# Gated cross-attention and mixture-of-experts block on one core: first step reordered on ScalarE and VectorE

**Profiler page.** The page is one execution under the profiler, slowest core; times in us unless marked ns, Lnnn a source line. Parts: engine busy times, 40 slices in busy tenths (PEclk is TensorE's granted clock), DMA queues, the critical chain, the costliest instruction groups (busy, mean ns, idle before and its releaser), DMA issues.

```text
span 530.8 us, 11773 instructions
## 1 busy us (share of the span) xinstructions
PE 483.5 (91%) x3668; PEld 322.1 (61%) x3669; DVE 326.3 (61%) x763; ACT 184.8 (35%) x370; POOL 240.1 (45%) x302
## 2 busy tenths in 40 slices
PE   7986889999989899977879999999999999999980
PEld 6563658585858585845456666666666666666640
DVE  2587899898989898873744444444444444444440
ACT  2686555656565656432411111111111111111110
POOL 1102225252525252460426655566556665566651
PEclk9998999999999999989799999999999999999995
DMA  8992366878685767688534554444444444444442
GB/s 272 409 406 75 112 202 144 206 135 212 140 217 153 203 114 203 137 119 129 169 101 61 84 88 89 80 79 79 81 82 87 86 85 89 83 79 79 79 84 35
DMA packets 39996, 71.20 MB, mean 134 GB/s; under 512 B 11104, under 2 KB 11360, under 8 KB 39456
## 3 DMA queue, kind: packets, MB, share of 16 engines
q1 hardware_dynamic: 30048, 49.82, 36.1%
q0 software_dynamic: 9920, 21.01, 22.5%
HBM read 47.31 MB, written 23.50 MB: 133 GB/s over the span
## 4 chain that ended last, share of the span: by engine, by line
PE 42%; DVE 27%; DMA 15%; issue 7%; ACT 5%; POOL 1%; POOLq 1%; SPq 0%; DVEq 0%; ACTq 0%
DMA out<-rows,add_rows 12%; PE d_ps L1407 9%; PE u_ps L1390 8%; PE g_ps L1390 8%; DVE wr L819 6%; PE u_ps L1258 4%; PE xt_ps L1384 2%; DVE rows L1158 2%; DMA stage<-wsrc 2%; PE g_ps L1258 2%; DVE mask L969 2%; DVE wr L928 2%; DVE stats_x L935 2%; DVE wr L914 2%; PE sim_ps L1398 2%
## 5 line engine op out<-in xcount | busy, mean ns | idle before, releaser
L531 POOL DMA_INDIRECT out<-rows,add_rows x39 | 62.3, 1598 | 67.8 <-DVE rows L1158 57.8
L1407 PE MATMUL d_ps<-wr,stage 128*128 x351 | 82.1, 379 | 1.0 <-DVE stage L870 1.0
L1390 PE MATMUL u_ps<-wr,slots_t 128*128 x468 | 82.5, 313 | 0.0
L1390 PE MATMUL g_ps<-wr,slots_t 128*128 x468 | 76.2, 313 | 2.3 <-DVE slots_t L1139 1.4
L1158 DVE TENSOR_SCALAR rows<-d_ps,meta,ffn_gate 128x512 f32<-128x512 f32 x39 | 31.6, 810 | 61.8 <-DMA out<-rows,add_rows 56.7
L1258 PE MATMUL u_ps<-ring,ws 128*128 128x256 f16 x480 | 59.1, 281 | 9.1 <-DVE act_h L844 5.4
L1390 PEld LDWEIGHTS g_ps<-wr,slots_t 128*128 128x128 f16 x468 | 45.6, 98 | 31.6 <-issue 4.1
L1258 PEld LDWEIGHTS u_ps<-ring,ws 128*128 128x128 f16 x480 | 47.4, 100 | 20.3 <-DVE act_h L844 5.7
L870 DVE COPY stage<-sim_ps 128x768 f16<-128x768 f16 x39 | 21.8, 558 | 60.4 <-PE sim_ps L1398 60.4
L1407 PEld LDWEIGHTS d_ps<-wr,stage 128*128 128x128 f16 x351 | 34.3, 98 | 37.2 <-issue 1.2
L496 POOL DMA_INDIRECT ring<-hid_d,gather_rows x41 | 41.4, 1011 | 33.4 <-POOL gather_rows L492 32.1
(11 more groups left out here) (194 smaller groups left out, 716.6 us busy)
## 6 DMA issues: line engine op xcount, KB each, us to landing
stage<-wsrc SPq DMA_DIRECT2D x64, 272.0 KB, 4.1
wr<-ssrc SPq DMA_DIRECT2D x4, 1088.0 KB, 17.6
wr<-xT SPq DMA_DIRECT2D x4, 1024.0 KB, 11.4
wr<-x SPq DMA_DIRECT2D x8, 512.0 KB, 6.8
x_d<-wr SPq DMA_DIRECT2D x16, 256.0 KB, 4.8
rows<-x_d SPq DMA_DIRECT2D x16, 256.0 KB
out<-rows SPq DMA_DIRECT2D x16, 256.0 KB, 4.3
hid_d<-wr SPq DMA_DIRECT2D x9, 256.0 KB, 3.8
```

The costliest lines, as they stand in the source:

```text
L531: pool.indirect_dma_start(out=out, out_offset=bass.IndirectOffsetOnAxis(add_rows[:, 1 - r:2 - r], 0), in_=rows[:, 1 - r, :], in_offset=Non ...
L1390: mm = pe.matmul(ps[:, 0:F], xs[:, a, c, :], w[:, b, at + c * F:at + (c + 1) * F], start=(c == 0 and i == 0), stop=(c == HC - 1 and i == 2))
L1407: mm = pe.matmul(d_ps[:, p, :], act_t[:, p, a, c, :], w[:, b, DOWN + c * H:DOWN + (c + 1) * H], start=(c == 0 and i == 0), stop=(c == FC - ...
```

**Old kernel.**

- median of 3 runs: 534.89 us (534.59 to 538.19)
- the profiled execution: 532.63 us, span 530.8 us
- granted TensorE clock, mean: 0.976 of full speed
- busy TensorE / VectorE / ScalarE / GpSimd: 91% / 61% / 35% / 45% of the span
- chain that ended last: TensorE / VectorE / DMA / ScalarE: 42% / 27% / 15% / 5% of the span

**Reference program.**

```python
def xattn(p, k_v, W_k, b_k, ln_gamma, ln_beta):          # p: normalized x, k_v: context
    kv  = k_v @ W_k.T + b_k
    out = einsum('bij,bjd->bid', p, kv)
    sim = einsum('bid,bjd->bij', out, kv) * 512 ** -0.5
    mu, var = mean(sim, -1), var(sim, -1)
    sim = (sim - mu) * rsqrt(var + 1e-6) * ln_gamma + ln_beta
    return softmax(sim, -1)

def ffn(x, ...):
    scores = softmax(x @ gate_weight.T)
    topk_w, topk_idx = top_k(scores, 2); topk_w = topk_w / sum(topk_w)
    y = sum over the 2 experts: topk_w * ((silu(x @ w_gate.T) * (x @ w_up.T)) @ w_down.T)
    return y + (silu(x @ sw_gate.T) * (x @ sw_up.T)) @ sw_down.T      # shared MLP

x = x + tanh(g_xattn) * xattn(layernorm(x), ctx, ...)
x = x + tanh(g_ffn) * ffn(layernorm(x), ...)
```

**Change tried.** On ScalarE the first tanh (`third_tanh(0, 0)`) and the copy of the last keys (`prep_keys(3)`) move from step 0, behind the first weight chunk, to places between the shared-weight chunks 3, 4 and 5, ahead of the second pair's exponential. On VectorE the first gate product (`third_gate(0, 0)`) moves ahead of `attention_top(1)` and the first hidden product (`third_hidden(0, 0)`) behind it, and in step 0 the moments of the second pair (`attention_var(1)`) follow directly on its addition, ahead of `weight_low(0)` and `shared_low(4)`. The instructions themselves and the later steps stay as they are.

```diff
@@ -672,9 +672,8 @@
             def step(m):
                 n, i, c = m + 1, STEP_FIRST[m], STEP_CHUNKS[m]
                 split_eighth(i)
-                third_tanh(m, 0)
-                if m == 0:
-                    prep_keys(3)
+                if m:
+                    third_tanh(m, 0)
                 for u in range(1, c - 4):
                     split_eighth(i + u)
                 norm(n)
@@ -722,8 +721,12 @@
             prep_kv(3)
             prep_xkv(2)
             square_sims(1)
-            for c in range(2, 6):
-                shared_high(c)
+            shared_high(2)
+            shared_high(3)
+            third_tanh(0, 0)
+            shared_high(4)
+            prep_keys(3)
+            shared_high(5)
             exp_sims(1)
             shared_high(6)
             shared_high(7)
@@ -1031,14 +1034,17 @@
             def step(m):
                 n, q, i, c = m + 1, m + 2, STEP_FIRST[m], STEP_CHUNKS[m]
                 attention_add(n)
-                third_gate(m, 0)
-                if m:
+                if m == 0:
+                    attention_var(n)
+                else:
+                    third_gate(m, 0)
                     half_low_half(m - 1)
                 weight_low(i)
                 if m == 0:
                     shared_low(4)
-                attention_var(n)
-                third_hidden(m, 0)
+                else:
+                    attention_var(n)
+                    third_hidden(m, 0)
                 attention_norm(n)
                 if m == 0:
                     shared_low(5)
@@ -1097,7 +1103,9 @@
             attention_scale(1)
             shared_low(2)
             attention_logits(1)
+            third_gate(0, 0)
             attention_top(1)
+            third_hidden(0, 0)
             shared_low(3)
             for m in range(NPAIR - 1):
                 step(m)
```

**Predicted.** The prediction took waits over ScalarE and VectorE at the first step's start to bound the kernel: 2.6 us off, 0.8 on, net 1.8, so 534.9 - 1.8 = 533.1 us, range 531.9 to 534.9.

**Effect.** The edit hardly moved the run time (-0.42%).

| | before | after |
|---|---|---|
| median | 535.36 us (532.97 to 538.19, 15 runs) | 533.45 us (531.87 to 535.27, 15 runs) |
| ratio to before | | 0.9958, 95% interval 0.9938 to 0.9977 |
| the profiled execution | span 530.8 us | span 532.5 us |

The changed kernel is about 2.2 us faster (0.42% of 535.36, by the interval 1.2 to 3.3 us; the medians differ by 1.91). The two profiled executions show the opposite, 532.5 after against 530.8 before: that of before (532.63 us) lay 2.7 us under its kernel's median, that of after (534.22 us) 0.8 us over its own. So one profile cannot judge a difference of this size as a whole; it has to be read stretch by stretch.

The account below looks back on a forecast made before the run.

Parts of the forecast that it names:

- the 1.8 us: Second pair's shift on VectorE: ready about 1.8 us sooner net, nearly all of it expected at the kernel's end.
- 1.15 wait for the tanh: VectorE, second pair's addition to shift: the wait for ScalarE's first tanh disappears, about 1.15 us (42.8 to 43.98).
- 0.69 gate: VectorE, second pair's addition to shift: the first gate product leaves this stretch, 0.69 us off.
- 0.6 hidden product: VectorE, second pair's addition to shift: the first hidden product leaves this stretch, about 0.6 us off.
- 0.2 wait for the root: VectorE before the shift: the 0.2 us wait for GpSimd's root is covered by weight and shared chunks following the moments.
- 0.8 us on before it: VectorE before the second pair's addition: gate and hidden product moved ahead make it reach the addition about 0.8 us later.
- The last keys: TensorE gets the last keys some 5 us sooner, freeing its queue; the normalization does not wait for them.
- Does it last?: Later steps to the end: loads, token turns and squares follow this normalization or VectorE's queue, so nearly all 1.8 us stays.
- The way to the other side: Weight chunk beside GpSimd's root slows from 0.64 to 1.64 us, exponential 0.8 late: 536.7 us; no separate chance given.

**Why the prediction was right.**

**The result.** Predicted were 533.1 us within 531.9 to 534.9, and a gain of about a third of a per cent. Measured were 533.45 us and a ratio of 0.9958 (0.9938 to 0.9977). The forecast took the 1.8 us from a median of 534.89; with more runs the median of before is 535.36, and the change is worth some 2.2 us. That the two absolute times lie so close is in part luck: measured a second time, the changed kernel had 530.91 us, under the range, with 533.54 before and again a ratio of 0.9958. The judgement rests on the ratio and on the stretch that was reordered.

**The main cause.** VectorE's order between the second pair's attention logits and its shift, the last value that ScalarE's normalization of that pair waits for: that stretch took 12.45 us before and 10.46 after, 1.99 us less, and two profiles of each kernel agree to 0.02 us. In it VectorE waited 1.15 us for the first tanh and then did a gate product, a weight chunk and a shared-weight chunk before it took the moments that the normalization needs. After, the moments come first, and the chunks run while GpSimd takes the root of the variance.

**The terms of the sum.** The prediction took 2.6 us off behind the addition of attention to the second pair (1.15 wait for the tanh, 0.69 gate, 0.6 hidden product, 0.2 wait for the root) and put 0.8 us on before it (gate ahead of the maximum, hidden product ahead of shared chunk 3). Measured were 2.73 off (7.57 to 4.84 us) and 0.74 on (4.88 to 5.62). The net of 1.99 against 1.8 is a small error in size, and no single term is off by more than 0.1.

**Which piece does it.** With the moments moved alone the stretch took 10.92 us: 1.53 of the 1.99 us. With the tanh, gate, hidden product and keys moved and the moments left in their old place it took 11.97, 0.48 less than before. With the keys' copy moved alone it took 12.45, nothing. The two parts, 1.53 and 0.48, add to 2.01, the whole. Tanh, gate and hidden product were not moved one by one, so the 0.48 is not divided further. The timed runs agree but are too coarse to divide 2 us by themselves (0.9984, interval 0.9970 to 0.9999, with the moments alone; 0.9985, interval 0.9966 to 1.0004, without them). The prediction let the wait for the tanh, its largest term, disappear because the tanh is made earlier. That step missed: with the moments moved alone the tanh came as late as before, and the wait vanished all the same, because the moments filled it; with the tanh early and the moments left, VectorE waited 0.54 us for ScalarE's half of the weight chunk and 0.80 us for the root (0.20 before) in its stead.

**The last keys.** The prediction said that TensorE gets them some 5 us sooner and that the normalization does not wait for that. TensorE began their products 7.95 us after the start of the logits before (44.48 against 36.53) and 3.30 us after it with the change (41.51 against 38.21), 4.65 sooner. With only this moved the kernel took 533.41 us against 533.49 (ratio 0.9994), and TensorE waited 2.79 us for the hidden product instead. The late keys had also slowed TensorE, which the prediction did not name: behind 4.51 us without work their eight products took 5.40 us, at a granted clock of 0.51 from 45 to 48 us, the lower of its two levels (1.2 and 2.4 GHz). With the change, and with the keys' copy moved alone, they took 3.68 us at a granted clock of 1.00. As the time stayed at 0.9994 with the keys alone, this is no visible part of the gain.

**Does it last?** The prediction expected nearly all of the gain at the end. Adding four passes of a shared chunk, 5.01 us, at that shift of the kernel before made the whole 0.93% slower, 5.0 us of 533.49 (by the interval 3.2 to 6.8). From this shift to the last pair's shift every profile has 159.14 to 159.42 us, with the delay or without. So a difference at this shift passes through all steps unchanged. The expert slots, 254.1 to 254.7 us in every profile, start with what comes before them. That VectorE's queue is what carries it was read from the chain of waits and not tried.

**The way to the other side** named a weight chunk that meets GpSimd's root and takes 1.64 us instead of 0.64; 0.64 is its part of the chain of waits, and its length in the timeline, as the 1.64 is, was 0.72. It did meet the root, but the chunk kept its 0.72 us, and the root was the one to grow, from 0.69 to 1.09 us (47.00 to 48.09). That cost nothing, since VectorE was busy with the shared chunk until 48.75. The Trainium skill, "SBUF — State Buffer", section "Who interferes with whom", says that a VectorE instruction with two SBUF inputs contends with a GpSimd instruction that reads SBUF, and that the order of issue decides which of the two is held up. The trace agrees for this order: the chunk had started at 46.83, and the root ended 0.54 us behind the chunk's end (47.55).

**What the prediction did not have**: how much single executions vary upstream of and behind the stretch. The statistics of the second pair's input began at 31.8 to 34.9 us, and the stretch of the last weight loads took 66.9 to 69.9. The first profile of after was therefore 1.7 us longer than that of before, although the kernel is faster. In the last of these stretches the profiles with the earlier tanh are the longer ones; the timed runs show no such cost, and its reason stays open.

**What to carry to other kernels.**

On an engine that is busy and works in order, put first what another engine waits for, and put work that nobody waits for, such as preparing weights, behind it, where it also covers the other engine's answer. A wait in the profile need not be removed at its source: useful work moved into it can do as well. When a change is worth less than the scatter of single executions, compare the two traces from a common event to the next one and not from the start of the span.

**What was not expected of the hardware.**

A root on 128x2 values on GpSimd took 0.69 us alone, and 1.67 to 1.81 us when a shared-weight chunk of VectorE (1.28 us) had started just before it. In the second profile of the changed kernel the chunk ran from 35.59 to 36.88 us and the root ended at 37.44, 0.56 later. In the second profile of the kernel before the root started first, at 35.56, the chunk at 35.59, and both kept nearly their usual lengths, 0.69 and 1.31 us. A difference of 0.1 us in who starts first thus goes with a root that is 1 us longer. Less than that reaches the logits, since VectorE is in the chunk until its end either way: with the long root it then waited another 0.58 us, in all six profiles that have it. By the section "Who interferes with whom" of the Trainium skill's "SBUF — State Buffer" the chunk should have been the one held up in the case where the root started first. Its 1.31 us show no such wait, and the measurement decides for this pair. Nor was a weight chunk held up that started at 46.17 us beside a root of 45.75 to 46.44, with the moments moved alone: it took its 0.72 us. A larger GpSimd operation did go with a longer VectorE one: beside 1.16 us on GpSimd that had started 0.1 us earlier, a weight chunk took 1.64 us instead of 0.72.
